# Unrolled tiles, and VectorE's short dependent instructions placed between top-k instructions of other heads

## What was changed

All 16 rounds are written out on every engine. On VectorE the helper functions are split into their instructions, and in rounds 1 to 15 these alternate with instructions of the top-k. The denominators move ahead of the last-but-one round of knock-outs; the maximum of z moves behind four searches of the last round; the last instruction of a round is now the reciprocal of the input scale. The semaphore that counts VectorE's steps is no longer cleared at the end of a round; each knock-out and search waits for its own head's count.

```diff
-            for i in range(-1, HEAD):
-                one(i, i % 2)
-            with eng.Fori(HEAD // 2, NT // 2 - 1) as pair:
-                one(2 * pair, 0)
-                one(2 * pair + 1, 1)
-            for i in range(NT - 2, NT):
+            for i in range(-1, NT):
                 one(i, i % 2)
             drain()
...
-                    knock_out(2, u, k0)
-                if live(t):
-                    attention_out(t, v)
-                if live(s):
-                    quantise_mid(s, u)
-                if live(i):
-                    k0 = n[0]
-                    largest(3, u, k1)
...
-                if live(t):
-                    result_stats(t)
-                if live(i):
-                    knock_out(3, u, k0, range(HG))
-                if live(t):
-                    quantise_in(t)
-                if live(i):
-                    knock_out(3, u, k0, range(HG, H))
-                if n[0]:
-                    dve.wait_ge(dve_step, n[0])
-                    dve.sem_clear(dve_step)
+                a = denominator(t, v)
+                knock_out(2, u, range(0, 2))
+                a = inverse(a)
+                knock_out(2, u, range(2, 4))
+                renormalise(t, a)
+                knock_out(2, u, range(4, 5))
+                a = attention_stats(t)
+                knock_out(2, u, range(5, 6))
+                spread(1, a)
+                knock_out(2, u, range(6, 8))
+                centre(t)
+                largest(3, u, range(0, 4))
+                if live(s):
+                    a = widest_mid(s)
+                largest(3, u, range(4, 6))
+                if live(s):
+                    a, dq = scales_mid(u, a)
+                largest(3, u, range(6, 8))
+                if live(s):
+                    inverse_mid(u, a)
+                knock_out(3, u, range(0, 1))
+                a = result_stats(t)
+                knock_out(3, u, range(1, 2))
+                spread(2, a)
+                knock_out(3, u, range(2, 5))
+                a = normalise(t)
+                knock_out(3, u, range(5, 6))
+                a = widest_in(a)
+                knock_out(3, u, range(6, 7))
+                a = scales_in(t, a)
+                knock_out(3, u, range(7, 8))
+                inverse_in(a)
```

More of the change, by code:

```diff
@@ L286, in gated_block @@
         LAG_OUT = 4
-        HEAD = LAG_OUT + 4
         CONSTS = 9 + 2 * B
@@ L291, in gated_block, with rounds @@
         PARAMS = 6 * 16
-        def rounds(eng, one, drain):
-            for i in range(-1, HEAD):
-                one(i, i % 2)
-            with eng.Fori(HEAD // 2, NT // 2 - 1) as pair:
-                one(2 * pair, 0)
-                one(2 * pair + 1, 1)
-            for i in range(NT - 2, NT):
+        def rounds(one, drain):
+            for i in range(-1, NT):
                 one(i, i % 2)
@@ L369, in drain @@
                     one(i, i % 2)
-            rounds(sp, one, drain)
+            rounds(one, drain)
             for u in range(2):
@@ L549, in drain @@
                 scale_diagonal(NT - 1)
-            rounds(pool, one, drain)
+            rounds(one, drain)
         @block.tensor
@@ L807, in drain @@
                     second_product(s, NT)
-            rounds(pe, one, drain)
+            rounds(one, drain)
         @block.scalar
@@ L1098, in drain @@
                 copy_ziT(NT - 1)
-            rounds(act, one, drain)
+            rounds(one, drain)
         @block.vector
@@ L1134, in row_max, with largest, knock_out @@
                                   ALU.max, negate=True).then_inc(max_done, 1)
[L1136 to L1143, removed]
+            found, knocked = [0] * H, [0] * H
+            def largest(r, u, heads):
                 src = wk if r else wt
                 for h in heads:
-                    dve.wait_ge(dve_step, seen + h + 1)
+                    if r:
+                        dve.wait_ge(dve_step, knocked[h])
+                    found[h] = step(dve.max(top8[:, h], src[:, u, h]))
+            def knock_out(r, u, heads):
+                src = wk if r else wt
+                for h in heads:
+                    dve.wait_ge(dve_step, found[h])
                     ins = dve.match_replace(wk[:, u, h], top8[:, h], src[:, u, h], KNOCKED)
@@ L1150, in knock_out, with stats_of, spread @@
                     else:
-                        step(ins)
-            def norm_stats(src, k):
-                a = step(dve.bn_stats(stats[:, k], src))
+                        knocked[h] = step(ins)
+            def stats_of(src, k):
+                return step(dve.bn_stats(stats[:, k], src))
+            def spread(k, a):
                 dve.wait_ge(dve_step, a)
@@ L1175, in last_silu, with denominator, inverse, renormalise @@
                                          op0=ALU.add, op1=ALU.mult).then_inc([part_done[2], z_done][n], 1)
-            def attention_out(t, v):
+            def denominator(t, v):
                 dve.wait_ge(o_done, t + 1)
-                a = step(dve.scalar_tensor_tensor(out=den[:], in0=zsum[:, v], scalar=RENORM_EPS, in1=o_ps[:, :, DH],
-                                                  op0=ALU.mult, op1=ALU.add))
+                return step(dve.scalar_tensor_tensor(out=den[:], in0=zsum[:, v], scalar=RENORM_EPS, in1=o_ps[:, :, DH],
+                                                     op0=ALU.mult, op1=ALU.add))
+            def inverse(a):
                 dve.wait_ge(dve_step, a)
-                a = step(dve.reciprocal(rden[:], den[:]))
+                return step(dve.reciprocal(rden[:], den[:]))
+            def renormalise(t, a):
                 dve.wait_ge(dve_step, a)
@@ L1185, in attention_out, with attention_stats, centre @@
                                   rden[:].unsqueeze(2).to_broadcast([P, H, DH]), ALU.mult).then_inc(o_used, 1)
+            def attention_stats(t):
                 dve.wait_ge(o_used, t + 1)
-                norm_stats(att[:], 1)
+                return stats_of(att[:], 1)
+            def centre(t):
                 dve.wait_ge(rstd_in[1], t + 1)
@@ L1194, in attention_out @@
                                          op0=ALU.subtract, op1=ALU.mult).then_inc(att2_done, 1)
+            def attention_out(t, v):
+                a = denominator(t, v)
[4 more added lines that the diff above has]
+                centre(t)
             def attention_add(t):
@@ L1206, in result_stats, with normalise @@
                 dve.wait_ge(x1_done, t + 1)
-                norm_stats(xs[:, ds(t, 1)].rearrange("p a d -> p (a d)"), 2)
-            def quantise_in(t):
+                return stats_of(xs[:, ds(t, 1)].rearrange("p a d -> p (a d)"), 2)
+            def normalise(t):
                 dve.wait_ge(rstd_done[2], t + 1)
@@ L1213, in quantise_in, with widest_in, scales_in @@
                 row = xs[:, ds(t, 1)].rearrange("p a d -> p (a d)")
-                a = step(dve.tensor_scalar(xn[:], row, mv[:, 2, 0:1], rstd[:, 2:3], ALU.subtract, ALU.mult))
+                return step(dve.tensor_scalar(xn[:], row, mv[:, 2, 0:1], rstd[:, 2:3], ALU.subtract, ALU.mult))
+            def widest_in(a):
                 dve.wait_ge(dve_step, a)
-                a = step(dve.tensor_reduce(amax1[:], xn[:], AX, ALU.max, apply_absolute_value=True))
+                return step(dve.tensor_reduce(amax1[:], xn[:], AX, ALU.max, apply_absolute_value=True))
+            def scales_in(t, a):
                 dve.wait_ge(dve_step, a)
@@ L1221, in quantise_in, with inverse_in, widest_mid, scales_mid @@
                 dve.tensor_scalar(dq1[:], amax1[:], CLIP, wmean[:, 0:1], ALU.max, ALU.mult).then_inc(dq_done, 1)
+                return a
+            def inverse_in(a):
                 dve.wait_ge(dve_step, a)
                 dve.reciprocal(qscale1[:], ramax1[:]).then_inc(xi_in, 1)
-            def quantise_mid(s, u):
+            def quantise_in(t):
+                a = normalise(t)
+                a = widest_in(a)
+                a = scales_in(t, a)
+                inverse_in(a)
+            def widest_mid(s):
                 dve.wait_ge(zT_done, s + 1)
-                a = step(dve.tensor_reduce(amax2[:], zT_ps(s), AX, ALU.max, apply_absolute_value=True))
+                return step(dve.tensor_reduce(amax2[:], zT_ps(s), AX, ALU.max, apply_absolute_value=True))
+            def scales_mid(u, a):
                 dve.wait_ge(dve_step, a)
@@ L1230, in quantise_mid, with inverse_mid @@
                 b = step(dve.tensor_scalar(dq2[:, u:u + 1], amax2[:], 2.0 * CLIP, wmean[:, 1:2], ALU.max, ALU.mult))
+                return a, b
+            def inverse_mid(u, a):
                 dve.wait_ge(dve_step, a)
                 dve.reciprocal(qscale2[:, u:u + 1], ramax2[:]).then_inc(zq_in, 1)
+            def quantise_mid(s, u):
+                a = widest_mid(s)
+                a, b = scales_mid(u, a)
+                inverse_mid(u, a)
                 return b
@@ L1243, in one @@
             def one(i, u):
[L1244 to L1247, removed]
```

(65 more changed lines are left out.)

## What the kernel has to compute

```python
rank = jnp.argsort(jnp.argsort(-attention_weight, axis=-1), axis=-1)
probs = jax.nn.softmax(scores, axis=-1) * (rank < TOP_K)
probs = probs / (jnp.sum(probs, axis=-1, keepdims=True) + RENORM_EPS)
out = jnp.einsum('bhqk,bhkd->bhqd', probs, vh)
out = (out - mu) * jax.lax.rsqrt(var + LN_EPS) * gamma + beta
...
x = x + jnp.tanh(g_xattn[0]) * _L0_xattn_ref(_layernorm(x), ctx, ctx, fside, gamma, beta)
# FFN: bit_linear quantises its input by the row's largest magnitude
h = silu(depthwise_conv1d(bit_linear(_layernorm(x), w1)))
x = x + jnp.tanh(g_ffn[0]) * bit_linear(h, w2)
```

## Baseline

| what | value |
|---|---|
| time, median of 3 runs | 425.62 us (424.63 to 425.79) |
| profiled execution, span | 425.3 us |
| VectorE (DVE) busy | 380.5 us, 89% |
| TensorE (PE) busy | 311.5 us, 73%, mean granted clock 0.898 |
| GpSimd (POOL) busy | 264.5 us, 62% |
| ScalarE (ACT) busy | 242.4 us, 57% |
| VectorE's longest wait in sum: z's row maximum for z's transposes in the buffer ps_b (line 726) | 6.8 us, 5 waits |
| VectorE's waits for the attention products (line 623) | 5.9 us, 2 waits |

### Its profile

How to read it: one execution, slowest core, us unless ns; L and a number is a source line. 1 busy time by engine, 2 the same in 40 slices (tenths; PEclk the granted TensorE clock), 3 DMA queues, 4 the chain that set the end, 5 groups by cost and what they waited for, 6 DMA issues and landing times. The chain is left out here.

```text
span 425.3 us, 8475 instructions
## 1 busy us (share of the span) xinstructions
PE 311.5 (73%) x2228; PEld 268.7 (63%) x2228; DVE 380.5 (89%) x1884; ACT 242.4 (57%) x585; POOL 264.5 (62%) x371
## 2 busy tenths in 40 slices
PE   1457676867769786778769787867969596957895
PEld 1236464756658675767758676756858395856793
DVE  4779899999998999989998999999899989994774
ACT  3675796736464657447464657557175736544234
POOL 6239696939485676849585676859477766735100
PEclk9999995798997899798997898998889968988899
DMA  8930020202020202002020201002020200000001
GB/s 257 273 106 1 5 57 1 61 1 62 1 61 0 73 2 65 9 2 72 2 73 2 72 0 40 32 3 69 0 72 0 72 2 13 2 12 2 15 12 37
DMA packets 26672, 17.42 MB, mean 41 GB/s; under 512 B 3544, under 2 KB 26636, under 8 KB 26639
## 3 DMA queue, kind: packets, MB, share of 16 engines
q1 hardware_dynamic: 26639, 17.05, 15.1%
HBM read 14.95 MB, written 2.10 MB: 40 GB/s over the span
## 5 line engine op out<-in xcount | busy, mean ns | idle before, releaser
L1147 DVE MATCH_REPLACE8 wk<-top,wk 128x154 f32<-128x154 f32 x384 | 111.4, 303 | 0.0
L657 PE MATMUL ps_a<-hid,diag 128*128 128x128 f32 (+1 forms) x648 | 98.4, 306 | 0.1
L657 PEld LDWEIGHTS ps_a<-hid,diag 128*128 128x128 f32 x648 | 91.4, 213 | 3.9 <-issue 2.3
L1141 DVE MAX8 top<-wk 128x8 f32<-128x154 f32 x384 | 88.7, 302 | 0.0
L593 PE MATMUL ps_s<-kbd,qT 128*128 128x308 f32 x128 | 50.9, 529 | 19.8 <-ACT qT L923 10.0
L427 POOL TENSOR_SCALAR keep<-wk 128x616 bf16<-128x616 f32 x30 | 52.7, 1757 | 0.5 <-issue 0.5
L880 ACT ACTIVATE ex<-ps_s,negmax 128x154 f32<-128x154 f32 x128 | 47.8, 389 | 4.1 <-DVE negmax L1133 3.8
L593 PEld LDWEIGHTS ps_s<-kbd,qT 128*128 128x128 f32 x128 | 26.7, 232 | 32.9 <-issue 17.6
L887 ACT ACTIVATE exT<-ps_b 128x640 f32<-128x640 f32 x31 | 21.8, 702 | 32.9 <-PE ps_b L613 32.9
L623 PEld LDWEIGHTS ps_o<-vmain,exT 128*128 128x128 f32 x256 | 39.9, 236 | 0.0
L623 PE MATMUL ps_o<-vmain,exT 128*128 128x33 f32 (+1 forms) x256 | 39.3, 304 | 0.0
(11 more groups left out here) (158 smaller groups left out, 750.2 us busy)
## 6 DMA issues: line engine op xcount, KB each, us to landing
wt<-in_fside_Bx8xSxS_dram SPq DMA_DIRECT2D x16, 616.0 KB, 4.7
out_dram<-res SPq DMA_DIRECT2D x16, 128.0 KB, 4.2
xs<-in_x_dram SPq DMA_DIRECT2D x1, 1792.0 KB, 10.6
hid<-in_L_ffn_w_dram SPq DMA_DIRECT2D x1, 1024.0 KB, 7.4
hid<-in_L_ffn_w_dram SPq DMA_DIRECT2D x2, 512.0 KB, 8.5
xs<-in_x_dram SPq DMA_DIRECT2D x1, 256.0 KB, 5.2
ctx_main<-in_ctx_dram SPq DMA_DIRECT2D x1, 256.0 KB
gam<-in_L_xattn_gamma_dram SPq DMA_DIRECT2D x1, 128.0 KB, 5.9
```

What stands on the lines that cost most here:

```text
L657: mm = pe.matmul(y_ps(s)[:, c], diag[:, c, k], hid[:, c, ds(col + k, P)], start=False, stop=(k == 2))
L1141: step(dve.max(top8[:, h], src[:, u, h]))
L1147: ins = dve.match_replace(wk[:, u, h], top8[:, h], src[:, u, h], KNOCKED)
```

## Expected

VectorE was taken to bound the kernel between start and drain, busy 380.5 of 425.3 us. The sum 425.6 - 16 - 3 + 3 - 2 gave about 408 us, 8 times in 10 between 402 and 416 us.

## On the chip

New time over old: 0.9605, so faster.

The changed kernel takes 409.56 us (408.01 to 410.46, 4 runs) against 425.71 us for the kernel before beside it: a ratio of 0.9605, 95% interval 0.9566 to 0.9644, 16 us faster. A median is over all runs of a kernel; a ratio leaves out runs more than 1.5% above the shortest of their kernel. Its profiled execution has a span of 405.7 us and took 408.01 us. The span of before is 425.3 us.

The account below looks back on a forecast made before the run.

Parts of the forecast that it names:

- Nine dependent neighbours: On VectorE, filling the gap behind nine instructions per tile whose results come next saves 0.12 us each, 16 us over 15 tiles.
- The boundary of a tile: VectorE's idle time between tiles, 0.77 us at a loop's turn; three turns and smaller boundaries give about 3 us.
- A new wait for GpSimd's reciprocal root: Three knock-outs instead of four cover the root, so VectorE waits an estimated 0.2 us per tile, 3 us lost.
- The start stays as it was: The kernel's start, like its drain, was claimed to stay unchanged; nothing was put into the sum for it.
- a risk for every tile: Denominators wanted 2.3 us earlier: if each tile waits 1.5 us there, about 429 us; chance of a slower kernel 0.05.
- Z's waits shrink by 2 us: Where z's transposes end last, its row maximum waits less, as four searches for maxima now precede it: 2 us saved.

## Review

### Why the prediction was right, and where its terms were off

The forecast was 408 us, between 402 and 416 us, and 409.56 us was measured. The main cause is the one forecast: **VectorE sets the length of a tile, and the time that it stood still behind instructions whose results the next one needs is gone.** An undisturbed tile fell from 23.03 to 21.88 us with the same instructions; that makes 12.2 of the 21.4 us that the eleven steady tiles, 4 to 14, lost in the traces. With the six instructions of the attention output put back as one block alone, the tile rose to 22.62 us and the kernel to 417.35 us; with five searches that nobody needs added per tile, the kernel rose to 423.27 us.

- *Nine dependent neighbours at 0.12 us, 1.1 us per tile, 16 us.* Right, and a little low: a tile without waits lost 1.1 us net of a new wait of 0.16 us, and the five pairs of the attention output measured 0.15 us each. (A tile was put at about 25 us on VectorE; the steady ones of before averaged 23.9 us, 262.6 us in eleven. The sum does not use it.)
- *The boundary of a tile, 3 us.* Right: 2.8 us of idle time there before, none after. But it needed only partly the written-out rounds: written out and otherwise as before, the kernel took 425.02 us against 427.41 us; the new order in the old loop took 408.70 us, the same gain as the whole change.
- *A new wait for GpSimd's reciprocal root, 0.2 us per tile, 3 us.* Right: 0.16 us per tile.
- *The start stays as it was.* Wrong. Moving the denominators ahead of the knock-outs was taken as a risk for every tile and not put into the sum; it cost nothing in the steady tiles, where the attention products ended 0.5 us or more earlier, but tiles 1 and 2 waited 3.09 and 2.88 us instead of 0.79 and 0 us, 5 us in all. With the block of the attention output back at its old place those waits were 0.81 and 0.23 us.
- *Z's waits shrink by 2 us, because four searches now precede z's maximum.* The size and the reason were wrong. The maximum starts 15.04 us into a tile instead of 14.89, since the shorter path ahead of it gives back what the searches add. The 6.8 us of these waits in the trace of before went because the transposes ended 13.4 to 14.6 us into the tile in all eleven steady tiles, and no longer 16.2 to 16.4 us in five of them: TensorE's clock no longer fell to 0.50 (1.2 GHz) in the stretch that they close. In the traces of all eight kernels z's maximum waited in just those steady tiles in which it did fall there.

The last two terms, both off, have opposite signs: 5 us were lost at the start, where nothing was put, and 6.8 us won on z's waits, where 2 us were put. That these two errors cancel is luck, and without it the sum would not have come out as close as it did.

What moved the clock is shown in part. The tile's length isn't it: the changed kernel padded to 23.0 us had one such wait of 0.3 us among eleven tiles. The place of the input scale may have a share: in the old order, written out, moving it alone behind the last knock-outs took the kernel from 425.02 to 419.92 us, with tiles no shorter. That this gain came through the clock is argued and not shown: in the traces three of eleven tiles waited with the scale early and two of eleven with it late, and the late one was that kernel's longest run. With the scale early in the new order two of eleven waited. So how often the clock falls there hangs on more than this one place, and what else moves it stays open. Whether it fell there in the other runs of the changed kernel, which took up to 410.46 us, no trace shows; their mean granted clock, 0.914 to 0.918, was that of the traced run, 0.916.

The Trainium skill's page "VectorE: DVE Perf Modes", section "The DRAIN you can't avoid", says that the next VectorE instruction can't begin until the pipeline is empty and that waits between chained instructions cost nothing extra; it points to an exception for an instruction that is not held. The trace shows the exception as the rule here, with a price: an instruction that needs nothing of its neighbour starts 0.07 us behind the start of one that lasts 0.15 us, one that does need it starts 0.04 us after the end, and the measured order was worth 0.15 us a pair. The measurement decides here.

### What to carry to other kernels

On the engine that sets the pace, look not only for idle time but for the start-to-start distance of neighbours: where a short instruction starts behind the end of the one that feeds it, put an independent instruction of another chain between them, and count the pairs times the gap. When an instruction is moved earlier for that, check its producer in the first tiles as well as in the steady ones. And where another engine's result was awaited only in some tiles, look at what differs in those tiles, the granted clock first, before putting it down to the distance.

### What the runs showed of the hardware that was not expected

TensorE's clock has two levels here, 1.00 (2.4 GHz) and 0.50 (1.2 GHz), and where in a tile the low one falls decides what it costs. At the start of a tile, at 207.9 to 211.2 us of the trace after, it cost VectorE nothing; a longer stretch there, 228.4 to 235.2 us, made it wait 0.37 us for the scores. In the stretch of the convolution, at 222.4 to 229.2 us of the trace before, it delayed z's transposes by about 2.8 us (16.4 us into the tile instead of 13.6) and VectorE by 1.5 us. Moving five VectorE instructions, those of the input scale, back by about 1.1 us took the old order, written out, from 425.02 to 419.92 us; how much of that came through the clock is not shown.
